# Second attention: ScalarE copies the projected queries and keys twice, GpSimd forms their remainder and the norm's variance

## The chip, the cores and the metric

The kernel runs on one core of a Trainium2 chip. The metric is the device time of one execution in microseconds (us). Three runs of the kernel before took 726.92, 729.52 and 729.8 us, so the median is 729.52 us.

## The reference

An audio tower of two layers works on 16 signals of 4096 samples. A tokenizer turns every signal into 255 windows of 64 samples (the kernel pads the 255 to 256, which makes 32 tiles of 128 tokens x 64 channels). Four blocks follow, each of the form `h = h + f(layernorm(h))`: attention 0, a mixture of 16 experts, attention 1, and a mixture of 8 experts. The change lies in attention 1 and in the layernorm that feeds the last mixture:

```python
def _layernorm(x, axis=-1, eps=1e-05):
    m = jnp.mean(x, axis=axis, keepdims=True)
    v = jnp.var(x, axis=axis, keepdims=True)
    return (x - m) / jnp.sqrt(v + eps)
...
qk = (x @ Wqk.T).reshape(Bb, Nn, 2, Hh, hd)           # 16 signals, 8 heads of 8 channels
patch_score = softmax(einsum('bhnd,bhmd->bhnm', q, k) * scale)
attn = (1.0 - g) * patch_score + g * pos_score[None]
out = einsum('bhnm,bhmd->bhnd', attn, v)
return out @ Wproj.T + bproj
```

## The kernel before, in words

The program is written engine by engine, with semaphores; nothing is scheduled automatically. Attention 1 goes through 16 signals (`b`), and each signal has four units (`p` = 0 to 3) of two heads. A unit passes through one *slot* of each engine's program. Signals 0 to 3 and the last two are written out; on TensorE, ScalarE and VectorE the others run in a loop over pairs of signals, and GpSimd's program is written out in full.

In the slot of unit `p`, each engine does its work in this order:

- TensorE: scores of the next unit (L1597), turned scores of the unit before (L1603), the stacking of a unit three ahead (L1591, from `parts`), the transposed maxima (L1656), and on odd `p` the product with the values (L1613). At `p` = 2 it turns the blend (L1679) and projects queries and keys of signal b+2 into the PSUM area `QK` (L1585). At `p` = 3 it projects the output (L1619) and turns the outputs (L1625); these overwrite columns of `QK`, so TensorE first waits until `QK` has been read.
- VectorE: row maxima of the next unit from PSUM (L2130, 1020 columns), the addition of the maximum to the queries (L2163), and the split of the maxima in two bf16 numbers (L2139, L2140). At `p` = 1 it takes the statistics of a finished signal (L447) and its mean and variance (L451 to L455). At `p` = 3 it forms the remainder of the projected queries and keys (`remains`, L2126) after the maxima, and after the outputs are turned it blends them (L2176, L2177, L2180) and adds the projection of a former signal to the residual (L2187).
- ScalarE: the exponentials (L1988), the copies of stacked queries and keys (L1962, L1964), of the outputs (L1982), and at `p` = 2 the bf16 copy of `QK` (`high`, L1970).
- GpSimd: for signal b the reciprocal root of the variance of signal b-3 (L460), its two scalings (L2399), the padded values (L2389, two copies), the columns of signal b+3 (`fetch`, L2373), the second and third bf16 part of signal b+2 (`split`, L2379 and L2381), and the blend with the positional part (L2394).

Queries and keys are held as three bf16 parts: `parts[:, 0]` is the rounded value, `rest` is the exact remainder in fp32, and the other two parts are split from `rest`. TensorE's stacking of signal b+1 waits for these parts (`s_parts`). The scores area has one buffer: scores of a unit wait for the maxima of the unit before. `Chain` (L66) is a helper that makes an engine wait for its own last instruction.

After the 16 signals, the last norms and the experts follow; there VectorE scales the last three signals itself (L472) while GpSimd still takes the roots.

Of the kernel before, what the change touches and what calls it, by code (L numbers as in the profile page):

```python
# [17 lines left out]
ALU = mybir.AluOpType  # L18
ACT = mybir.ActivationFunctionType
# [7 lines left out]
B, SIG = 16, 4096  # L27
# [7 lines left out]
D = WIN  # L35
# [52 lines left out]
def tower(nc, x, taps, consts, w_raw, gate_b0, w1_01, b1_0, w2_0, b2_0, gamma,  # L88
          split_sel, wpos, wproj, bproj, b1_1, w2_1, b2_1, out):
    with ExitStack() as ctx:  # L90
# [335 lines left out]
        class TileNorm:  # L426
# [3 lines left out]
            def __init__(self, tag, link, work, n):  # L430
                self.link, self.n = link, n
                self.parts = work[:, 0:6 * n].rearrange("p (t s) -> p t s", t=n)
                self.both = work[:, 6 * n:8 * n].rearrange("p (t s) -> p t s", t=n)
                self.var, self.rs, self.nh = (work[:, 8 * n + k * n:9 * n + k * n] for k in range(3))
                self.step = work[:, 11 * n:11 * n + 1]
                self.shift, self.minus, self.eps = (work[:, k * n:k * n + n] for k in (12, 13, 14))
                self.s_half_way = sem(tag + "_norm_shift")
                self.s_var, self.s_rs, self.s_nh = sem(tag + "_norm_var"), sem(tag + "_norm_rsd"), sem(tag + "_minus_half")

# [10 lines left out]
            def variance(self):  # L450
                nc.vector.memset(self.step, 0.0)  # L451
                for t in range(self.n):
                    last = nc.vector.bn_aggr(self.both[:, t], self.parts[:, t])
                self.link(last)
                nc.vector.tensor_tensor(self.var, self.both[:, :, 1], self.eps, ALU.add).then_inc(self.s_var, 1)  # L455

            def root(self, pool, i):

# [1011 lines left out]
        def attention1_and_experts1(block, e0):  # L1470
# [3 lines left out]
            def take(n, dt=F32):  # L1474
# [41 lines left out]
            s_T, s_E, s_v, s_PV, s_O = (sem("L1_" + n) for n in ("turned_scores", "exps", "values_padded", "outputs", "outputs_in_sbuf"))  # L1516
            s_OT, s_otr, s_bl, s_oTp, s_oT, s_y, s_fin = (sem("L1_" + n) for n in (
                "outputs_turned", "turned_outputs_read", "blended", "blend_turned", "blend_in_sbuf", "projected", "added"))
            s_zero = sem("L1_max_zeroed")
            link = chain(nc.vector, "L1_dve")  # L1520
            norm = TileNorm("L1", link, mid[:, 6096:6144], 2)

# [52 lines left out]
            def _(pe):  # L1575
                def project(b, par):
                    pe.wait_ge(s_xs, b + 1)
                    if not isinstance(b, int) or b >= 1:
                        pe.wait_ge(s_rest, b)
                    if not isinstance(b, int) or b >= 4:  # L1580
                        pe.wait_ge(s_otr, b - 3)
                    if not isinstance(b, int) or b >= 5:
                        pe.wait_ge(s_fin, b - 4)
                    for n, kind in enumerate((0, 0, 1)):
                        last = nc.tensor.matmul(QK, w64[:, n, QK1], xs[par][:, kind], start=(n == 0), stop=(n == 2))  # L1585
                    last.then_inc(s_qkp, 1)
# [41 lines left out]
                def slot(j, k, do=("unit", "turned", "pv", "tail")):  # L1628


                    U = 2 * PAIRS * j + k
                    known = isinstance(j, int)
                    par, p = at(k)
                    b = 2 * j + par
                    if "unit" in do and (not known or U + 1 < UNITS):
                        pe.wait_ge(s_q, U + 2)
                        pe.wait_ge(s_k, U + 2)
                        pe.wait_ge(s_max, U + 1)
                        scores(k + 1)
                    if "turned" in do and (not known or U >= 1):  # L1640
                        pe.wait_ge(s_qm, U)
                        if not known or U >= 2:
                            pe.wait_ge(s_E, U - 1)
                        turned_scores(k - 1)
                    if "unit" in do and (not known or U + 3 < UNITS):
                        if p == 1:
                            pe.wait_ge(s_parts, b + 2)
                        pe.wait_ge(s_q, U + 3)
                        pe.wait_ge(s_k, U + 3)
                        stack(at(k + 3)[0], at(k + 3)[1])  # L1650
                    if "unit" in do:
                        pe.wait_ge(s_mhl, U + 1)
                        if p == 0 and (not known or b >= 2):
                            pe.wait_ge(s_otr, b - 1)
                        for tq in range(2):
                            last = nc.tensor.transpose(MT[:, P * tq:P * tq + P], mhl[k % 2][:, tq], ident_b[:])  # L1656
                        last.then_inc(s_mtp, 1)
                    if "pv" in do and p % 2 == 1 and (not known or U >= 3):
                        pe.wait_ge(s_E, U - 1)
                        if p == 3:  # L1660
                            pe.wait_ge(s_v, b + 1)
                        if not known or U >= 5:
                            pe.wait_ge(s_O, PAIRS * j + (k - 3) // 2)
                        outputs(k - 3)
                    if p == 3 and (not known or b >= 1) and "tail" in do:
                        if not known or b + 2 < B:
                            pe.wait_ge(s_rest, b + 3)
                        if "unit" in do:
                            pe.wait_ge(s_qm, U + 1)
                        if not known or b >= 2:  # L1670
                            projected(b)
                        if not known or b <= B:
                            outputs_turn(b, par)
                    if "tail" in do:
                        if p == 2 and (not known or b >= 2):
                            pe.wait_ge(s_bl, b - 1)
                            if not known or b >= 3:
                                pe.wait_ge(s_fin, b - 2)
                            nc.tensor.transpose(BT, blend.rearrange("p t d -> p (t d)"), ident).then_inc(s_oTp, 1)  # L1679
                        if p == 2 and (not known or b + 2 < B):  # L1680
                            project(b + 2, par)
# [275 lines left out]
            def _(act):  # L1957
# [8 lines left out]
                def high(b, par):  # L1966
                    act.wait_ge(s_qkp, b + 1)
                    if not isinstance(b, int) or b >= 2:
                        act.wait_ge(s_st, PAIRS * (b - 1))
                    nc.scalar.activation(parts[par][:, 0], QK, ACT.Copy).then_inc(s_hi, 1)  # L1970

                def slot(j, k, do=("unit", "exp", "o")):
                    U = 2 * PAIRS * j + k
# [144 lines left out]
            def _(dve):  # L2118
                link.eng = dve

                def remains(b, par):

                    dve.wait_ge(s_hi, b + 1)
                    if not isinstance(b, int) or b >= 2:
                        dve.wait_ge(s_parts, b - 1)
                    nc.vector.tensor_tensor(rest[par], QK, parts[par][:, 0], ALU.subtract).then_inc(s_rest, 1)  # L2126

                def maxima(U, k):
                    dve.wait_ge(s_S, U + 1)
                    nc.vector.tensor_reduce(mx[k % 2], S[:, :, :, 0:NW], AX.X, ALU.max).then_inc(s_max, 1)  # L2130
# [19 lines left out]
                def slot(j, k, do=("unit",)):  # L2150
                    U = 2 * PAIRS * j + k
                    known = isinstance(j, int)
                    par, p = at(k)
                    b = 2 * j + par
                    if "unit" in do:
                        if not known or U + 1 < UNITS:
                            maxima(U + 1, k + 1)
                        if p == 3 and (not known or b + 2 < B):
                            remains(b + 2, par)
                        dve.wait_ge(s_mtp, U + 1)  # L2160
                        if not known or U >= 2:
                            dve.wait_ge(s_T, U - 1)
# [1 line left out]
                        if not known or U + 1 < UNITS:  # L2164
                            max_parts(U + 1, k + 1)
                    if p == 1 and (not known or b >= 3):

                        norm.stats(res[:, span(2 * (b - 3), 2)])
                        if not known or b >= 4:
                            dve.wait_ge(s_nx, b - 3)  # L2170
                        norm.variance()
                    if p == 2 and "unit" not in do:
                        scale_twice(b - 3)
                    if p == 3 and (not known or 1 <= b <= B):
# [60 lines left out]
                dve.wait_ge(s_zero, 2)  # L2235
                norm.start()
                dve.wait_ge(e0.s_selb, 1)
                remains(0, 0)
                values_out(4)
                pos_values_scaled(0)  # L2240
                pos_values_scaled(1)
                values_out(5)
                remains(1, 1)
                pos_values_scaled(2)
                values_out(6)
                pos_values_scaled(3)
# [7 lines left out]
                for j in range(2):  # L2254
                    for k in range(2 * PAIRS):
                        slot(j, k)
                per = 2 * (4 + 2 + 2)
                link.loop(lambda j: [slot(j, k) for k in range(2 * PAIRS)], 2, B // 2 - 1, per)
                for k in range(2 * PAIRS):
                    slot(B // 2 - 1, k)  # L2260
# [103 lines left out]
            def _(pool):  # L2364
# [8 lines left out]
                    nc.gpsimd.tensor_copy(xs[par], xab[:, :, b]).then_inc(s_xs, 1)  # L2373

                def split(b, par):
                    pool.wait_ge(s_rest, b + 1)
                    if not isinstance(b, int) or b >= 2:
                        pool.wait_ge(s_st, PAIRS * (b - 1))
# [25 lines left out]
                def slots(b, par):  # L2404
                    known = isinstance(b, int)
                    if not known or b >= 3:
                        norm.root(pool, b - 3)
                        scale_twice(b - 3)
                    if not known or b + 1 < B:
                        pad(b + 1, 1 - par)  # L2410
# [46 lines left out]
                    tl = slice(TC * c, TC * c + TC)  # L2457
                    nc.gpsimd.tensor_tensor(res[:, tl], res[:, tl], x2[:, tl, 0], ALU.add).then_inc(s_with_x, 1)

                norm.root(pool, B - 3)  # L2460
                add_pos(B - 1)
                for c in range(CH - 2):
                    add_x(c)
                norm.root(pool, B - 2)
                norm.root(pool, B - 1)
                for c in range(CH - 2, CH):
                    add_x(c)

# [126 lines left out]
```

## Time and profile before

| | |
|---|---|
| median of three runs | 729.52 us |
| profiled execution | 728.98 us |
| its span, first to last instruction | 727.2 us (1.8 us lie around it) |
| TensorE busy | 631.7 us, 87% |
| VectorE busy | 571.1 us, 79% |
| ScalarE busy | 501.2 us, 69% |
| GpSimd busy | 351.6 us, 48% |
| mean granted TensorE clock | 0.968 of full speed |
| units of attention 1: first to last row maxima | 484.1 to 643.2 us |

Busy shares are averages over stages with different limits. What a change in a stage is worth is read from the chain of waits inside the stage: which instruction ends last before the next one can start.

### The profile page before, as it was taken

To read this page: it belongs to the slowest core of one execution; us is meant where nothing else is said; L and a number is where in the kernel's file an instruction comes from. 1 tells how busy PE (TensorE), PEld (TensorE's weight loads), DVE (VectorE), ACT (ScalarE), POOL (GpSimd) and SP (SyncE) were. 2 spreads that over 40 slices of the span, in tenths; PEclk is the share of its full clock that TensorE was granted. 3 is DMA by queue.
4 is the path that set the end of the run, shared out by engine and by line. 5 is a ranking of instruction groups with operands and counts; after the bars stand their busy time and mean duration, and the time that the engine had idled before them with its cause. 6 is when DMAs were issued, how large, how long until landed. Compare 5 with 4: busy or idle time off the path is not lost.

```text
span 727.2 us, 16349 instructions
## 1 busy us (share of the span) xinstructions
PE 631.7 (87%) x4940; PEld 347.4 (48%) x4940; DVE 571.1 (79%) x1627; ACT 501.2 (69%) x1264; POOL 351.6 (48%) x440
## 2 busy tenths in 40 slices
PE   5548998999999997999999998699898889877895
PEld 4534665566666664222222225355565555554331
DVE  6676786777777776789999989659888888959753
ACT  2746875888888874567777777648777777755552
POOL 1006577778878775523444444725354555423000
PEclk9858999999999999999999999799999999998999
DMA  4030000000000000633333330000000000000011
GB/s 112 1 116 1 1 3 0 0 0 0 0 0 0 0 1 3 205 118 119 117 117 114 108 117 16 2 0 2 2 1 0 0 0 0 1 1 1 11 23 27
DMA packets 22422, 24.37 MB, mean 34 GB/s; under 512 B 12390, under 2 KB 13414, under 8 KB 22118
## 3 DMA queue, kind: packets, MB, share of 16 engines
q1 hardware_dynamic: 20135, 23.31, 10.3%
q10 hardware_dynamic: 2239, 0.49, 0.3%
q8 instruction: 22, 0.36, 0.2%
q14 instruction: 26, 0.21, 0.1%
HBM read 22.48 MB, written 1.31 MB: 33 GB/s over the span
## 4 chain that ended last, share of the span: by engine, by line
PE 51%; DVE 25%; issue 9%; ACT 3%; POOL 2%; DMA 2%; SPq 0%; DVEq 0%; POOLq 0%; ACTq 0%
PE ps L726 8%; PE ps L762 8%; DVE big L1110 6%; PE ps L1591 5%; PE ps L1613 4%; PE ps L720 4%; DVE big L2130 3%; DVE big L1151 3%; PE ps L1597 2%; DVE big L1060 2%; PE ps L712 2%; PE ps L1884 2%; PE ps L708 2%; PE ps L1861 2%; PE ps L1728 1%
## 5 line engine op out<-in xcount | busy, mean ns | idle before, releaser
L1367 POOL TENSOR_TENSOR big<-big 128x1024 f32<-128x1024 f32 x64 | 119.8, 1893 | 47.0 <-DVE big L1171 47.0
L949 ACT ACTIVATE big<-ps,big 128x255 f32<-128x255 f32 x256 | 117.0, 483 | 10.0 <-DVE big L1165 7.5
L911 ACT ACTIVATE big<-ps,b1s 128x512 f32<-128x512 f32 x128 | 80.7, 682 | 29.4 <-PE ps L644 28.3
L1165 DVE TENSOR_REDUCE big<-ps 128x4 f32<-128x1020 f32 x64 | 75.1, 1213 | 26.0 <-PE ps L720 26.0
L1988 ACT ACTIVATE big<-ps 128x1024 f32<-128x1024 f32 x64 | 65.9, 1030 | 33.1 <-PE ps L1603 30.8
L726 PE MATMUL ps<-cst,big 128*128 128x128 f32 x512 | 78.3, 287 | 7.0 <-POOL big L1367 3.0
L2130 DVE TENSOR_REDUCE big<-ps 128x4 f32<-128x1020 f32 x64 | 78.1, 1220 | 6.8 <-DVE res L2187 2.5
L1177 DVE COPY mid<-ps 128x512 f32<-128x512 f32 x96 | 63.5, 686 | 19.0 <-PE ps L726 15.7
L726 PEld LDWEIGHTS ps<-cst,big 128*128 128x128 f32 x512 | 55.5, 143 | 41.5 <-issue 20.8
L644 PE MATMUL ps<-big,wall 64*128 64x512 f32 x256 | 72.1, 640 | 0.4 <-ACT big L882 0.4
L655 PE MATMUL ps<-big,w2s 128*64 128x512 f32 x256 | 69.0, 616 | 2.6 <-DVE big L1151 2.2
L762 PE MATMUL ps<-mid,big 128*64 128x256 f32 (+1 forms) x512 | 69.9, 393 | 0.0
L1151 DVE SCALAR_TENSOR_TENSOR big<-ps,b2s,mid 128x512 f32<-128x512 f32 x64 | 48.0, 749 | 10.3 <-DMA mid<-spread_w 6.8
L949 ACT ACTIVATION_READ_ACCUMULATOR big<-ps,big 128x1 f32 x256 | 55.6, 217 | 0.0
L1591 PE MATMUL ps<-big,selqk 128*128 128x256 bf16 x384 | 52.8, 273 | 0.7 <-ACT big L1964 0.4
L465 POOL TENSOR_TENSOR big<-big 128x4 f32<-128x4 f32 x16 | 16.4, 1028 | 65.0 <-DVE big L455 64.9
L1110 DVE TENSOR_TENSOR big<-big 128x512 f32<-128x512 f32 x56 | 47.1, 841 | 0.0
L937 ACT ACTIVATE big<-ps 128x512 f32<-128x512 f32 x64 | 34.9, 602 | 12.6 <-PE ps L708 10.4
L460 POOL TENSOR_TENSOR mid<-mid 128x2 f32<-128x2 f32 x16 | 11.5, 716 | 61.7 <-DVE mid L455 61.7
L1591 PEld LDWEIGHTS ps<-big,selqk 128*128 128x128 bf16 x384 | 32.7, 97 | 17.1 <-issue 13.5
L1597 PE MATMUL ps<-big 64*128 64x256 bf16 x256 | 25.4, 273 | 17.8 <-DVE big L2130 17.7
L762 PEld LDWEIGHTS ps<-mid,big 128*64 128x64 f32 (+1 forms) x512 | 31.3, 137 | 19.0 <-issue 8.4
(282 smaller groups left out, 1317.7 us busy)
## 6 DMA issues: line engine op xcount, KB each, us to landing
mid<-spread_w SPq DMA_DIRECT2D x128, 128.0 KB, 2.8
mid<-in_split_sel SPq DMA_DIRECT2D x1, 1536.0 KB, 7.5
wall<-in_w SPq DMA_DIRECT2D x1, 1280.0 KB, 6.7
out_tokens<-res SPq DMA_DIRECT2D x16, 56.0 KB, 1.6
cst<-in_consts SPq DMA_DIRECT2D x1, 520.5 KB, 5.0
pexp<-in_w_raw SPq DMA_DIRECT2D x1, 512.0 KB, 5.5
w2s<-in_w SPq DMA_DIRECT2D x1, 512.0 KB, 3.3
mid<-in_taps ACTq DMA_DIRECT2D x1, 320.0 KB, 3.9
```

The costliest lines, as they stand in the source:

```text
L644: last = nc.tensor.matmul(H1(e, j), wst[0][half, f:f + P], xc[q][half], start=True, stop=True)
L655: last = nc.tensor.matmul(Y(e)[D * j:D * j + D], w2s[0][:, 2 * e + j], hid[e % 2][j], start=True, stop=True)
L726: last = nc.tensor.transpose(AT[:, j, c, P * tq:P * tq + P], e_sb[r % 4][:, j, tq, P * c:P * c + P], ident)
L762: last = nc.tensor.matmul(O[D * j:D * j + D, par], val[par][0:n, c, D * h:D * h + D], a_sb[r % 4][0:n, j, c], start=(g == 0 and a == 0 and ...
L911: last = nc.scalar.activation(hid[e % 2][j], H1(e, j), ACT.Relu, bias=b1s[0][:, 2 * e + j:2 * e + j + 1])
L949: last = nc.scalar.activation(e_sb[r % 4][:, jj, tq, 0:NW], S[:, 2 * (r % 2) + jj, tq, 0:NW], ACT.Exp, scale=-1.0, bias=minus[r % 4][:, jj ...
L1110: ins = nc.vector.tensor_tensor(acc[q], acc[q], part[e % 2], ALU.add)
L1151: nc.vector.scalar_tensor_tensor(out=acc[q] if e == 0 else part[e % 2], in0=Y(e), scalar=b2s[:, e:e + 1], in1=cb[e % RING], op0=ALU.add, o ...
L1165: nc.vector.tensor_reduce(minus[r % 4], S[:, 2 * a:2 * a + 2, :, 0:NW], AX.X, ALU.min).then_inc(s_mx, 1)
L1367: nc.gpsimd.tensor_tensor(e_sb[r % 4], e_sb[r % 4], bc(inverse[r % 4].unsqueeze(3), [P, 2, 2, 256]), ALU.mult).then_inc(s_A, 1)
L1591: last = nc.tensor.matmul(out_, selqk[:, 2 * p + n, part], parts[par][:, part], start=(part == 0), stop=(part == 2))
L2130: nc.vector.tensor_reduce(mx[k % 2], S[:, :, :, 0:NW], AX.X, ALU.max).then_inc(s_max, 1)
```

## The change

The bf16 rounding of `QK` stays on ScalarE, which now also copies `QK` in fp32 into `rest` (`s_raw`). The subtraction that forms the remainder moves from VectorE (`remains`, with `QK` read from PSUM) to GpSimd (in place in `rest`, at the head of `split`). TensorE's two waits for `QK` to be free go from `s_rest` to `s_raw`.

VectorE keeps the statistics of the norm (L447), and its memset, two aggregations and the addition of epsilon go. GpSimd takes the six numbers of the statistics per tile and works out mean and variance in eight small instructions ahead of the root. VectorE's wait for `s_nx` moves from the middle of the `p` = 1 slot to its head. At the end of the stage the three `norm.root` calls become `norm.variance_and_root`.

```diff
+            def stats_alone(self, tiles):
+                for t in range(self.n):
+                    last = nc.vector.bn_stats(self.parts[:, t], tiles[:, t])
+                last.then_inc(self.s_var, 1)
+
+            def variance_and_root(self, pool, i, link):
+                pool.wait_ge(self.s_var, i + 1)
+                even, odd = self.parts[:, :, 1:3], self.parts[:, :, 4:6]
+                nc.gpsimd.tensor_tensor(self.apart, even[:, :, 0], odd[:, :, 0], ALU.subtract)
+                nc.gpsimd.tensor_tensor(self.both[:, :, 0], even[:, :, 0], odd[:, :, 0], ALU.add)
+                link(nc.gpsimd.tensor_tensor(self.var, even[:, :, 1], odd[:, :, 1], ALU.add))
+                nc.gpsimd.tensor_scalar(self.both[:, :, 0], self.both[:, :, 0], 0.5, None, ALU.mult)
+                nc.gpsimd.tensor_scalar(self.var, self.var, 1.0 / D, EPS, ALU.mult, ALU.add)
+                link(nc.gpsimd.tensor_tensor(self.apart, self.apart, self.apart, ALU.mult))
+                link(nc.gpsimd.tensor_scalar(self.apart, self.apart, 0.25, None, ALU.mult))
+                link(nc.gpsimd.tensor_tensor(self.var, self.var, self.apart, ALU.add))
+                nc.gpsimd.tensor_tensor(self.rs, self.var, self.nh, ALU.pow).then_inc(self.s_rs, 1)
...
@@ TensorE: project, and the tail of slot p = 3
-                        pe.wait_ge(s_rest, b)
+                        pe.wait_ge(s_raw, b)
...
-                            pe.wait_ge(s_rest, b + 3)
+                            pe.wait_ge(s_raw, b + 3)
@@ ScalarE: high
                     nc.scalar.activation(parts[par][:, 0], QK, ACT.Copy).then_inc(s_hi, 1)
+                    if not isinstance(b, int) or b >= 2:
+                        act.wait_ge(s_parts, b - 1)
+                    nc.scalar.activation(rest[par], QK, ACT.Copy).then_inc(s_raw, 1)
@@ VectorE
-                def remains(b, par):
...
-                    nc.vector.tensor_tensor(rest[par], QK, parts[par][:, 0], ALU.subtract).then_inc(s_rest, 1)
...
+                    if p == 1 and (not known or b >= 4):
+                        dve.wait_ge(s_nx, b - 3)
                     if "unit" in do:
                         if not known or U + 1 < UNITS:
                             maxima(U + 1, k + 1)
-                        if p == 3 and (not known or b + 2 < B):
-                            remains(b + 2, par)
...
                     if p == 1 and (not known or b >= 3):
-                        norm.stats(res[:, span(2 * (b - 3), 2)])
-                        if not known or b >= 4:
-                            dve.wait_ge(s_nx, b - 3)
-                        norm.variance()
+                        norm.stats_alone(res[:, span(2 * (b - 3), 2)])
@@ GpSimd: split, slots
                 def split(b, par):
+                    pool.wait_ge(s_raw, b + 1)
+                    nc.gpsimd.tensor_tensor(rest[par], rest[par], parts[par][:, 0], ALU.subtract).then_inc(s_rest, 1)
                     pool.wait_ge(s_rest, b + 1)
...
-                        norm.root(pool, b - 3)
+                        norm.variance_and_root(pool, b - 3, link_p)
```

## Rows read from the trace of the kernel before

**Rows 1.** Stretches: us, then busy us (instructions) of PE, PEld, DVE, ACT, POOL; clock.
```profile
545.00:565.90 20.90, 18.22 (x215) 11.98 (x213) 18.07 (x56) 15.51 (x33) 9.96 (x18) 1.00 0.00 0
```
**Rows 2.** Chain that ended last, 552 to 566 us: start, length, engine and line.
```profile
553.01 1.00 PE ps L1613 x16
554.02 0.42 PE ps L1619 x2
554.43 0.45 PE ps L1625 x4
...
555.20 0.18 DVE big L2177
...
556.11 1.23 DVE big L2130
```
**Rows 3.** Timeline of VectorE, 545 to 580 us: start, length, engine, line, shapes.
```profile
549.33 0.36 DVE L447 BATCH_NORM_STATS2 mid<-res 128x6 f32 x2
...
550.11 1.22 DVE L2130 TENSOR_REDUCE big<-ps 128x4 f32<-128x1020 f32 x1
...
551.44 0.17 DVE L2139 TENSOR_TENSOR big<-big 128x4 bf16<-128x4 f32 x1
...
553.07 0.41 DVE L2126 TENSOR_TENSOR big<-ps,big 128x256 f32<-128x256 f32 x1
...
553.80 0.50 DVE L2140 TENSOR_TENSOR big<-big 128x4 bf16<-128x4 f32 x1
554.91 0.26 DVE L2176 RECIPROCAL big<-ps 128x16 f32<-128x16 f32 x1 [0.62 <-PE ps L1625]
```
**Rows 4.** Timeline of TensorE, 545 to 572 us.
```profile
549.62 0.40 PE L1597 MATMUL ps<-big 64*128 64x256 bf16 x4
...
558.02 0.83 PE L1591 MATMUL ps<-big,selqk 128*128 128x256 bf16 x6
```
**Rows 5.** Timeline of GpSimd: one row at 459 us, then one signal's work.
```profile
458.98 0.20 POOL L467 TENSOR_TENSOR big<-big 128x4 f32<-128x4 f32 x1
...
550.26 0.72 POOL L460 TENSOR_TENSOR mid<-mid 128x2 f32<-128x2 f32 x1 [4.62 <-DVE mid L455]
551.08 1.58 POOL L2399 TENSOR_SCALAR big<-res,mid 128x128 f32<-128x128 f32 x2
552.72 0.41 POOL L2389 COPY mid<-vall 128x64 f32<-128x64 f32 x2
553.07 0.61 POOL L2373 COPY big<-cols_area 128x512 bf16<-128x512 bf16 x1
553.65 0.61 POOL L2379 TENSOR_TENSOR big<-big 128x256 bf16<-128x256 f32 x1
554.34 0.67 POOL L2381 TENSOR_TENSOR big<-big 128x256 bf16<-128x256 f32 x1
```
**Rows 6.** Groups of GpSimd by line: count, busy us, mean ns, idle before.
```profile
L1409 POOL TENSOR_SCALAR small<-big 128x8 f32<-128x8 f32 x1 | 0.2, 238 | 0.1
```
**Rows 7.** Timeline of ScalarE, 545 to 580 us.
```profile
551.98 0.41 ACT L1970 ACTIVATE big<-ps 128x256 bf16<-128x256 f32 x1
...
555.47 1.02 ACT L1988 ACTIVATE big<-ps 128x1024 f32<-128x1024 f32 x1 [1.00 <-PE ps L1603]
```
**Rows 8.** Who waited for whom, 518 to 640 us: total us, times, longest.
```profile
PEld ps L1619 <- DVE big L2126: 4.5, 11, 0.4
```
**Rows 9.** Timeline of all engines, the end of the stage.
```profile
642.23 0.40 PE L1597 MATMUL ps<-big 64*128 64x256 bf16 x4
...
643.22 1.22 DVE L2130 TENSOR_REDUCE big<-ps 128x4 f32<-128x1020 f32 x1
...
665.30 0.35 DVE L447 BATCH_NORM_STATS2 mid<-res 128x6 f32<-128x64 f32 x2
...
667.64 0.60 DVE L472 TENSOR_SCALAR big<-res,mid 128x128 f32<-128x128 f32 x2
...
670.26 1.29 DVE L2322 TENSOR_TENSOR big<-big,ps 128x512 f32<-128x512 f32 x2 [0.19 <-PE ps L1874]
```

More of the change, by code:

```diff
@@ L435, in __init__ @@
                 self.step = work[:, 11 * n:11 * n + 1]
-                self.shift, self.minus, self.eps = (work[:, k * n:k * n + n] for k in (12, 13, 14))
+                self.shift, self.minus, self.eps, self.apart = (work[:, k * n:k * n + n] for k in (12, 13, 14, 15))
                 self.s_half_way = sem(tag + "_norm_shift")
@@ L1518, in attention1_and_experts1 @@
                 "outputs_turned", "turned_outputs_read", "blended", "blend_turned", "blend_in_sbuf", "projected", "added"))
-            s_zero = sem("L1_max_zeroed")
+            s_zero, s_raw = sem("L1_max_zeroed"), sem("L1_qk_copied")
             link = chain(nc.vector, "L1_dve")
@@ L2119, in _ @@
                 link.eng = dve
-                def remains(b, par):
-                    dve.wait_ge(s_hi, b + 1)
-                    if not isinstance(b, int) or b >= 2:
-                        dve.wait_ge(s_parts, b - 1)
-                    nc.vector.tensor_tensor(rest[par], QK, parts[par][:, 0], ALU.subtract).then_inc(s_rest, 1)
                 def maxima(U, k):
@@ L2237, in _ @@
                 dve.wait_ge(e0.s_selb, 1)
-                remains(0, 0)
                 values_out(4)
@@ L2242, in _ @@
                 values_out(5)
-                remains(1, 1)
                 pos_values_scaled(2)
@@ L2256, in _ @@
                         slot(j, k)
-                per = 2 * (4 + 2 + 2)
+                per = 2 * (4 + 2)
                 link.loop(lambda j: [slot(j, k) for k in range(2 * PAIRS)], 2, B // 2 - 1, per)
@@ L2458, in add_x @@
                     nc.gpsimd.tensor_tensor(res[:, tl], res[:, tl], x2[:, tl, 0], ALU.add).then_inc(s_with_x, 1)
-                norm.root(pool, B - 3)
+                norm.variance_and_root(pool, B - 3, link_p)
                 add_pos(B - 1)
@@ L2463, in _ @@
                     add_x(c)
-                norm.root(pool, B - 2)
-                norm.root(pool, B - 1)
+                norm.variance_and_root(pool, B - 2, link_p)
+                norm.variance_and_root(pool, B - 1, link_p)
                 for c in range(CH - 2, CH):
```

## The prediction

> **What bounds the kernel now.** I read the page's chain first. Attention 1 spans 160 of the 727 us, so I then cut the stage out by stretches. Over two signals of steady state, 20.9 us, TensorE is busy for 18.2 us, VectorE for 18.1, ScalarE for 15.5 and GpSimd for 10.0 [rows 1]. By these shares VectorE looks like a bound, and work taken from it looks like time won. The chain says where that holds. Over one signal it runs through TensorE alone, from the second unit's scores to the turned outputs at 554.88 us: value product, output projection and turning follow each other without a gap (553.01 + 1.00, 554.02 + 0.42, 554.43 + 0.45) [rows 2]. Only then does it cross to VectorE: reciprocal, its product with the gate (L2177, 555.20 us), blend, residual, and the row maxima at 556.11 us, whose end frees the scores area [rows 2]. So VectorE's work counts in one place of a signal, the 2.5 us from the turned outputs to the end of these maxima. Elsewhere it has slack: it stood idle for 0.62 us before the reciprocal, until TensorE had turned the outputs [rows 3].
>
> **The change part by part.** Below, S is the end of the statistics of a signal, 549.33 + 0.36 = 549.69 us [rows 3].
>
> *Remainder off VectorE.* It goes 14 times in the slots of `p` = 3 (and twice before the units start), at 0.41 us each (L2126). It stands between the maxima and the idle 0.62 us [rows 3], so its time turns into more idle time: gain 0. TensorE's projection no longer waits for it, but that projection already follows the value product without a gap [rows 2]: gain 0, upper bound in the rivals.
>
> *Variance off VectorE.* Between the statistics' end and the next maxima lie 0.42 us (549.69 to 550.11) [rows 3]. Those maxima could not have begun earlier: the scores that they read end at 549.62 + 0.40 = 550.02 us [rows 4], so at most 0.09 us of it is real, and the maxima's reader is later still. Gain 0. The last signal differs, since it stacks and projects nothing more: its scores end at 642.63 us and the maxima start at 643.22 us [rows 9]. Of these 0.59 us the variance is worth 0.4. Gain 0.4 us, once.
>
> *Second copy on ScalarE.* A copy like the first, 0.41 us (L1970), pushed in ahead of an exponential and the copies of the next stacked unit. The next exponential but one has waited 1.00 us for TensorE [rows 7], which covers it. Without that cover it would cost 0.41 x 14 = 5.7 us; with it 0. Its wait for `s_parts` concerns a signal split two signals earlier and is long met. TensorE's wait for `QK` ends sooner (the copy is done about 552.7 us, the subtraction ended at 553.48).
>
> *Variance on GpSimd.* Five products or sums and three scalings of 2 numbers per row, then the root. The nearest rows are a sum of 4 numbers, 0.20 us (L467) [rows 5], and a scaling of 8 numbers, 0.24 us [rows 6]. The far end is the root itself, 0.72 us for 2 numbers (L460) [rows 5], but that is the power. I take 5 x 0.20 + 3 x 0.24 = 1.72 us. Four of them are waited for; a wait costs 0.08 us (554.26 to 554.34) [rows 5], together 0.32. Four are not, and overlap their successor: the two padding copies take 0.41 us, but the next instruction starts 0.35 us after the first, so 0.06 each, together 0.24 [rows 5]. That is 1.80 us, and 6.4 us by the far end. GpSimd starts 0.08 after S, adds 1.80 and 0.72, and has its root at S + 2.60. Before, it stood idle for 4.62 us waiting for the variance, so GpSimd has the room.
>
> *Remainder on GpSimd.* From the root's end to L2379 were 2.67 us (550.98 to 553.65) [rows 5]. There the subtraction now begins: S + 5.27 = 554.96 us. Its form is closest to L2381, 0.67 us, so it ends at 555.63. The two splits follow with 0.08 + 0.61 and 0.08 + 0.67, and the parts are ready at S + 7.38 = 557.07 us. TensorE needs them for the stacking at 558.02 us [rows 4]: 0.95 us to spare, cost 0.
>
> *Where GpSimd now meets VectorE.* This is the term that I don't set to 0. L2140 has two inputs in SBUF. It took 0.50 us at 553.80, while L2379 ran on GpSimd until 554.26, and ended 0.04 us after it, where its twin L2139 takes 0.17 [rows 3, 5]. So a VectorE sum of two SBUF operands waits for a GpSimd sum that runs at its start. Today that stall falls into VectorE's idle time. L2177, the product on the chain at 555.20, also reads two SBUF operands, and GpSimd's subtraction now runs from 554.96 to 555.63. L2177 would end at 555.67 instead of 555.38: 0.29 us. Depending on how far GpSimd is at that moment it lies between 0 and 0.54 us (a sum that has just begun: 0.67 + 0.04 - 0.17). I take 0.25, a little under the point value because the small instructions have half the numbers of the rows that price them. Signals 3 to 13 have both a variance and a split: 11 x 0.25 = 2.8 us (0 to 5.9).
>
> Not every GpSimd instruction stalls: L2139 took its 0.17 us at 551.44, in the middle of the scalings of 551.08 to 552.66 [rows 3, 5]. The Trainium skill states a wider rule (SBUF — State Buffer, "Who interferes with whom"): a VectorE instruction with two SBUF inputs contends with any GpSimd instruction that reads SBUF, and the one that starts first holds the port to its end. The trace agrees for sums and differs for the scalings. By the wide rule L2177 would also wait if the fetch (a copy) ran there instead, so being later than my estimate would not save GpSimd from the collision; by the rows that is undecided.
>
> *VectorE's moved wait.* `s_nx` at the head of the `p` = 1 slot holds the maxima, the addition, their split and the next statistics. The scalings that it waits for end at about S + 4.3, 554.0 us; the slot begins close to 558 us. Cost 0.
>
> *The end of the stage.* The statistics of signal 14 end at 665.65 us; the root then comes at 668.3, where VectorE wanted to scale at 667.64 [rows 9]: it waits some 0.7 us. Until its next fixed point, 670.26, where it waited 0.19 us for TensorE [rows 9], VectorE saves one variance (about 0.4). What is left, 0.1 us, is taken as 0 (bounds 0 and 0.7).
>
> **The sum.** 2.8 - 0.4 = +2.4 us. Against the profiled execution, 728.98 us (span 727.2 and 1.8 around it), this gives 731.4. That execution lies 0.5 us below the median of the runs shown, 729.52, so a median of 731.9.
>
> **The rivals.**
> - *The freed VectorE time counts.* For it: the weight loads of the output projection waited 4.5 us in total for the remainder, 11 times [rows 8], and VectorE is busy for 86% of the stretch [rows 1]. Against it: the matrix products behind these loads start without a gap [rows 2]. If all of it came back, with no collision: 729.5 - 4.5 - 0.4 = 724.6 us.
> - *Nothing meets.* If the small instructions run some 0.3 us faster together, the subtraction ends before L2177 begins and the next sum has not started: 729.5 - 0.4 = 729.1 us.
> - *The collision is met in full, the slower end.* L2177 meets a sum just begun, in every signal: 11 x 0.54 - 0.4 = +5.5, 735.0 us. It decides from about 0.4 us a signal. For it: GpSimd now works in one unbroken row from S to S + 7.4, so something always runs at L2177's place (S + 5.5). Against it: the phase has to fit. The Trainium skill's rule above, by which copies hold the port too, makes this more likely than the rows alone.
> - *The parts come late.* If the eight small instructions take 0.40 us each, GpSimd needs 8 x 0.48 = 3.84 us instead of 1.80. The parts then come at S + 9.4, 1.1 us after TensorE wants them, in 11 signals: 729.5 + 12 = 741.5 us. It decides once the eight exceed 2.75 us. Against it: L467 with 0.20 us.
>
> **How the numbers follow.** Forecast 731.9 us, chance 0.50, its own range 729.9 to 733.5. Nothing meets, 729.1: 0.16. Freed time counts, 724.6: 0.12. Full collision, 735.0: 0.15. Late parts, 741.5: 0.07. A range of 727.5 to 736.0 us leaves out the first rival's core and the last, 0.19 together. A measurement of this kernel can tell 0.5%, 3.65 us, from no change, so below 725.9 is faster and above 733.2 slower. Faster: 0.12. Slower: 0.15 + 0.07 and a tail of the forecast, 0.24. Same: 0.64.
>
> **What would show it.** L2176 idle before it grows from 0.6 to about 0.9 us or more (the freed time turned into waiting). L2177 takes 0.3 to 0.7 us instead of 0.18 in signals 3 to 13, and the scores of the third unit wait longer for their maxima. L460 ends at about S + 2.6, and the eight instructions take about 0.2 us each. The stacking L1591 never waits for GpSimd's parts. The prediction is wrong if L2177 keeps its 0.18 us and the period shrinks, if TensorE waits for `s_parts`, or if TensorE begins to wait for ScalarE's copies (L1962, L1964) in front of the scores.

## The result, and the profile after

The changed kernel takes 735.64 us (median of five runs, 733.93 to 736.55); the kernel before took 729.29 us in runs on the same chip (726.92 to 729.8). The ratio is 1.0096, 95% interval 1.0071 to 1.0122: slower by about 1%. The profiled execution took 736.55 us, its span is 733.4 us, 6.2 more than before.

The page of the kernel after, busy time of the engines:

```profile
PE 641.0 (87%) x4940; PEld 349.4 (48%) x4940; DVE 560.2 (76%) x1547; ACT 505.2 (69%) x1280; POOL 387.9 (53%) x584
```

VectorE has 11 us less work than before, GpSimd 36 more. The difference lies in attention 1: from the first to the last row maxima (now L2145, 483.72 to 649.31 us) it takes 165.6 us where it took 159.2. Stretches of the kernel after (columns as in [rows 1]):

```profile
545.00:565.90 20.90, 17.59 (x207) 11.04 (x204) 16.90 (x44) 15.43 (x33) 13.49 (x34) 1.00 0.00 0
...
566.00:570.00 4.00, 2.28 (x22) 1.39 (x21) 2.69 (x6) 2.02 (x5) 3.30 (x7) 1.00 0.00 0
570.00:574.00 4.00, 3.95 (x32) 2.02 (x32) 2.45 (x9) 1.77 (x3) 0.50 (x3) 0.57 0.00 0
...
594.00:598.00 4.00, 4.00 (x35) 1.86 (x34) 2.45 (x7) 2.41 (x5) 2.02 (x9) 0.57 0.00 0
```

The first row answers to [rows 1]: VectorE 1.2 us less, GpSimd 3.5 us more, TensorE less busy. The last two are new: twice in the stage the granted clock drops to its lower level (1.2 in place of 2.4 GHz) for some 3.4 us, which makes 0.57 of full speed over a stretch of 4 us.

Chain of the kernel after, the crossing to VectorE that [rows 2] showed, one signal:

```profile
555.03 0.42 PE ps L1638 x2
555.45 0.45 PE ps L1644 x4
555.92 0.27 DVE big L2187
556.22 0.71 DVE big L2188
...
557.64 1.23 DVE big L2145
```

L2188 is the product that was L2177: 0.71 us where it was 0.18. Timeline of VectorE after, answering to [rows 3], and one later signal:

```profile
550.31 0.36 DVE L459 BATCH_NORM_STATS2 mid<-res 128x6 f32 x2
...
551.08 1.22 DVE L2145 TENSOR_REDUCE big<-ps 128x4 f32<-128x1020 f32 x1 [0.40 <-PE ps L1616]
...
555.92 0.26 DVE L2187 RECIPROCAL big<-ps 128x16 f32<-128x16 f32 x1 [1.23 <-PE ps L1644]
556.22 0.70 DVE L2188 TENSOR_TENSOR big<-big,tail 128x16 f32<-128x16 f32 x1
...
579.63 0.17 DVE L2188 TENSOR_TENSOR big<-big,tail 128x16 f32<-128x16 f32 x1
```

Timeline of GpSimd after, answering to [rows 5]:

```profile
550.76 0.20 POOL L466 TENSOR_TENSOR mid<-mid 128x2 f32<-128x2 f32 x1 [3.12 <-DVE mid L459]
550.91 0.20 POOL L467 TENSOR_TENSOR mid<-mid 128x2 f32<-128x2 f32 x1
551.06 0.20 POOL L468 TENSOR_TENSOR mid<-mid 128x2 f32<-128x2 f32 x1
551.35 0.24 POOL L469 TENSOR_SCALAR mid<-mid 128x2 f32<-128x2 f32 x1
551.65 0.19 POOL L470 TENSOR_SCALAR mid<-mid 128x2 f32<-128x2 f32 x1
551.91 0.20 POOL L471 TENSOR_TENSOR mid<-mid 128x2 f32<-128x2 f32 x1
552.19 0.22 POOL L472 TENSOR_SCALAR mid<-mid 128x2 f32<-128x2 f32 x1
552.50 0.20 POOL L473 TENSOR_TENSOR mid<-mid 128x2 f32<-128x2 f32 x1
552.77 0.73 POOL L474 TENSOR_TENSOR mid<-mid 128x2 f32<-128x2 f32 x1
553.61 1.60 POOL L2410 TENSOR_SCALAR big<-res,mid 128x128 f32<-128x128 f32 x2
...
555.63 0.62 POOL L2382 COPY big<-cols_area 128x512 bf16<-128x512 bf16 x1
556.21 0.67 POOL L2386 TENSOR_TENSOR big<-big 128x256 f32<-128x256 f32 x1
556.97 0.61 POOL L2390 TENSOR_TENSOR big<-big 128x256 bf16<-128x256 f32 x1
...
578.95 0.67 POOL L2386 TENSOR_TENSOR big<-big 128x256 f32<-128x256 f32 x1
```

Read the two timelines side by side. GpSimd's subtraction L2386 starts at 556.21 us and ends at 556.88; VectorE's product starts 0.01 us later and ends at 556.92. The fetch L2382 also still runs at that start (to 556.25). In the later signal the subtraction is over at 579.62 us, the product starts at 579.63 and takes its 0.17 us. All 16 products of that line in one row (minimum, median, maximum in ns):

```profile
L2188 DVE TENSOR_TENSOR big<-big,tail x16: 174/400/704, 503.5 to 661.3; 128x16 f32<-128x16 f32 x16
```

In eight signals it took 0.62 to 0.70 us. In five of them the fetch is over and the subtraction has run for 0.07 us when the product starts; in the other three the fetch still runs, as above. The scores of the unit behind wait for it, TensorE after:

```profile
559.01 0.40 PE L1616 MATMUL ps<-big 64*128 64x256 bf16 x4 [1.26 <-DVE big L2145]
570.05 0.40 PE L1616 MATMUL ps<-big 64*128 64x256 bf16 x4 [1.74 <-DVE big L2145]
...
592.93 0.40 PE L1616 MATMUL ps<-big 64*128 64x256 bf16 x4 [1.74 <-DVE big L2145]
```

Behind each of the last two waits the granted clock falls (the stretches from 570 and 594 us above).

What this adds up to is seen in the time from one signal's maxima to the next signal's, signals 4 to 14, worked out from the starts of every fourth row of maxima (the third line is an experiment, below):

```
before        10.29 10.38 10.56 10.27 10.59 10.27 10.59 10.27 10.59 10.27 10.21
after         10.75 10.81 11.03 10.80 12.61 10.28 12.55 10.23 11.04 10.80 10.25
turned again  10.74 10.79 11.02 10.79 11.03 10.78 11.03 10.77 11.03 10.78 10.25
```

Six signals are 0.43 to 0.53 us longer (mean 0.48): the product alone. Two are 2.0 us longer: the product, and 1.5 us of slow clock. The signals right behind these two are unchanged: there the product came behind the subtraction (579.63 us) or behind the first split (602.41 us) and took 0.17 us. The last signal's maxima take 0.42 us less (8.23 us to 7.81). 8 x 0.48 + 2 x 1.5 - 0.4 = +6.4 us.

### The profile page after: what moved, and what is told of

Read it like the earlier page. It is cut to its first block, busy times and chain, and to the rows that moved or that the text cites. A ratio compares the mean times of both kernels' runs of the same rounds, so it can differ in the third digit from the quotient of the medians.

```text
span 733.4 us, 16390 instructions
## 1 busy us (share of the span) xinstructions
PE 641.0 (87%) x4940; PEld 349.4 (48%) x4940; DVE 560.2 (76%) x1547; ACT 505.2 (69%) x1280; POOL 387.9 (53%) x584
## 4 chain that ended last, share of the span: by engine, by line
PE 55%; DVE 24%; issue 8%; ACT 3%; POOL 2%; DMA 1%; DVEq 0%; SPq 0%; POOLq 0%; ACTq 0%
PE ps L745 8%; PE ps L781 8%; DVE big L1129 5%; PE ps L1610 5%; PE ps L1632 4%; PE ps L739 4%; DVE big L2145 3%; PE ps L663 3%; DVE big L1170 2%; PE ps L1616 2%; PE ps L1903 2%; PE ps L674 2%; PE ps L1880 2%; PE ps L727 2%; PE ps L731 2%
## 5 line engine op out<-in xcount | busy, mean ns | idle before, releaser
L2145 DVE TENSOR_REDUCE big<-ps 128x4 f32<-128x1020 f32 x64 | 78.0, 1219 | 14.9 <-PE ps L1616 9.6
L663 PE MATMUL ps<-big,wall 64*128 64x512 f32 x256 | 74.3, 658 | 0.4 <-ACT big L901 0.4
L674 PE MATMUL ps<-big,w2s 128*64 128x512 f32 x256 | 70.8, 631 | 1.6 <-DVE big L1170 1.2
L739 PE MATMUL ps<-big 32*128 32x256 f32 x512 | 36.7, 400 | 1.9 <-ACT big L968 1.7
```

Of the source, the lines that this page charges most:

```text
L663: last = nc.tensor.matmul(H1(e, j), wst[0][half, f:f + P], xc[q][half], start=True, stop=True)
L674: last = nc.tensor.matmul(Y(e)[D * j:D * j + D], w2s[0][:, 2 * e + j], hid[e % 2][j], start=True, stop=True)
```

## The experiments

Ratios are to the kernel before, with 95% intervals; beside the first four experiments it took 728.27 us, beside the next four 728.62, beside the last four 727.73. My theory: the whole loss hangs on one 0.17-us instruction that reads two SBUF operands while GpSimd runs a sum. Its rival: GpSimd's added work, or the second copy, holds the pipeline elsewhere.

**One operand out of SBUF.** The kernel after, the reciprocal's result kept in PSUM.

```diff
-            rinv = work[:, 8:24].rearrange("p (t h) -> p t h", t=2)
+            rinv = ps[:, 7, 384:400].rearrange("p (t h) -> p t h", t=2)
```

> The changed kernel, only that VectorE's reciprocal of the softmax sums is written to PSUM, so that its product with the gate (0.63 to 0.70 us in the changed kernel, 0.17 undisturbed) has one SBUF operand in place of two. All of GpSimd's and ScalarE's added work stays. Port theory (the product waits for a GpSimd sum, and the longer TensorE waits that follow let the clock fall twice): the product takes 0.17 to 0.20 us in all 16 signals, the period of a signal is again 10.3 to 10.6 us, median 728.5 to 730.5 us. Rival theory (GpSimd's longer work or ScalarE's second copy delays TensorE, and the stretched product is only where the wait shows): the median stays at 734 to 736 us.

Measured: 727.99 us, ratio 0.9996 (0.9976 to 1.0015). GpSimd and VectorE, and all 16 products:

```profile
552.68 0.67 POOL L2386 TENSOR_TENSOR big<-big 128x256 f32<-128x256 f32 x1
...
552.69 0.17 DVE L2188 TENSOR_TENSOR big<-ps,tail 128x16 f32<-128x16 f32 x1
...
L2188 DVE TENSOR_TENSOR big<-ps,tail x16: 173/174/175, 501.1 to 652.5; 128x16 f32<-128x16 f32 x16
```

The product again starts 0.01 us behind the subtraction, and takes 0.17 us. With nothing else altered, the whole 1% is gone and the stage is back at 159.2 us. The rival falls. The Trainium skill says (SBUF — State Buffer, "Who interferes with whom") that a VectorE instruction with at most one SBUF input, outside the modes that use two ports, does not contend with GpSimd; these rows agree.

**Each half of the change alone, and the copy alone.** First the remainder moves and the norm stays on VectorE, then the reverse; last the kernel before with ScalarE's second copy into a scratch tile that nobody reads.

```diff
@@ remainder only
-                norm.variance_and_root(pool, B - 3, link_p)
+                norm.root(pool, B - 3)
...
@@ norm only
-                    nc.gpsimd.tensor_tensor(rest[par], rest[par], parts[par][:, 0], ALU.subtract).then_inc(s_rest, 1)
...
@@ copy only
+                    nc.scalar.activation(scratch[par], QK, ACT.Copy).then_inc(s_raw, 1)
```

> Half of the change: ScalarE copies twice and GpSimd subtracts, but mean and variance stay on VectorE. Port theory: GpSimd's last split then runs from about 555.1 to 555.8 us (scale of the trace before) and the product at 555.2 us meets it in signals 3 to 13, 0.4 us each: median 733 to 735 us. Rival theory (the eight small instructions are what is too slow): at most 730.5 us.

> The other half: GpSimd works out mean and variance, the remainder stays on VectorE. The first split then begins 5.5 us after the statistics, within 0.05 us of the product. Port theory: signals in which the split begins first have a product of 0.6 to 0.7 us, the others 0.17, and the median lies between 728.5 and 734 us in proportion (0.45 us for each stretched product). Rival theory (the eight small instructions are what is too slow): 734 to 736 us whatever the product takes.

> The kernel before with only ScalarE's second copy added (into a scratch area that nobody reads; VectorE's subtraction waits for it as well). Port theory: ScalarE's 0.26 us net in a signal is covered by its wait for TensorE, 729 to 730 us. Rival theory (ScalarE's copy is on the path): 14 x 0.26 = 3.6 us more, 733 us.

Measured: remainder only 734.96 us, 1.0087 (1.0061 to 1.0113); norm only 734.61, 1.0086 (1.0053 to 1.0119); copy only 727.62, 1.0002 (0.998 to 1.0024). All products of remainder only, one collision of norm only, and all products of copy only:

```profile
L2189 DVE TENSOR_TENSOR big<-big,tail x16: 174/489/591, 504.0 to 660.1; 128x16 f32<-128x16 f32 x16
```
```profile
555.20 0.61 POOL L2396 TENSOR_TENSOR big<-big 128x256 bf16<-128x256 f32 x1
...
555.22 0.62 DVE L2194 TENSOR_TENSOR big<-big,tail 128x16 f32<-128x16 f32 x1
```
```profile
L2181 DVE TENSOR_TENSOR big<-big,tail x16: 174/174/176, 503.1 to 654.5; 128x16 f32<-128x16 f32 x16
```

Either half costs nearly the whole, so the two are not additive: each shifts GpSimd's row by a different amount, and another of its sums lands on the product. In remainder only it is the second split, in nine signals (0.49 to 0.59 us), in norm only the first split in eight signals and the second in one (0.56 to 0.63 us). The clock fell once in the stage of the first and twice in that of the second. Norm only lies in the range that its expectation gave to the rival, the eight small instructions. But its product is stretched, and remainder only, which has none of the eight, is as slow; so the rival does not hold. ScalarE's copy costs nothing that the interval shows, as the prediction had it.

**Moving only the place.** Three kernels: after, with a memset of 256 numbers ahead of the padding; after, with the split directly behind the root; and before, with none of the change but two memsets of 640 numbers behind the scalings.

```diff
@@ GpSimd later (after)
+                        link_p(nc.gpsimd.memset(idle, 0.0))
...
@@ split first (after)
+                    if not known or b + 2 < B:
+                        split(b + 2, par)
                     if not known or b >= 3:
...
@@ before, later
+                        for _ in range(2):
+                            link_p(nc.gpsimd.memset(idle, 0.0))
```

> The kernel after with one GpSimd memset of 256 numbers between the scalings and the padding, which moves everything behind it some 0.4 us later; then the fetch, a copy of 128x512 bf16, should run when VectorE's product with the gate (L2188 in the kernel after) starts, and the subtraction only some 0.4 us later. If only GpSimd's sums hold the product back: the product takes 0.17 us in all signals, about 728 to 729 us, +0.0%. If a copy that is running holds it too: 0.3 to 0.6 us in most signals, 732 to 735 us. If the cost were GpSimd's amount of work and not its meeting with one instruction, more work would cost more: 736 us or above.

> The kernel after with GpSimd's order changed: the split (subtraction and two splits) directly behind the root, then the scalings, the padding and the fetch. The product with the gate then starts beside the scalings or the padding, not beside a sum. If the collision with GpSimd's sums is the whole cost: the product takes 0.17 us in all signals and the stage its 159.2 us, 727.5 to 729.5 us, same as the kernel before. If scalings with two inputs or padding copies hold it as well: 0.3 to 0.6 us in most signals, 732 to 736 us. If the earlier parts or the later scalings matter by themselves, TensorE or VectorE waits for them, which no theory here expects.

> The kernel before, with no part of the change, but with two GpSimd memsets of 640 numbers behind the scalings, which move its two split sums some 1.4 us later, so that L2379 runs when VectorE's product (L2177) starts. If the place of GpSimd's sums is the cause: the product takes 0.4 to 0.7 us in signals 3 to 13 and the kernel about 731 to 735 us though nothing of the change is in it. If the cause is the change's work (more GpSimd work on data, the second copy): no change, 728.3 us.

Measured: GpSimd later 731.87 us, 1.0041 (1.0018 to 1.0065); split first 727.49, 0.9991 (0.9964 to 1.0018); before, later 732.78, 1.0054 (1.0028 to 1.0079). GpSimd and VectorE in these three, in that order:

```profile
554.55 0.61 POOL L2383 COPY big<-cols_area 128x512 bf16<-128x512 bf16 x1
555.13 0.67 POOL L2387 TENSOR_TENSOR big<-big 128x256 f32<-128x256 f32 x1
...
554.78 0.40 DVE L2189 TENSOR_TENSOR big<-big,tail 128x16 f32<-128x16 f32 x1
```
```profile
552.68 1.60 POOL L2410 TENSOR_SCALAR big<-res,mid 128x128 f32<-128x128 f32 x2
...
553.02 0.18 DVE L2188 TENSOR_TENSOR big<-big,tail 128x16 f32<-128x16 f32 x1
```
```profile
556.00 0.61 POOL L2380 TENSOR_TENSOR big<-big 128x256 bf16<-128x256 f32 x1
...
556.15 0.49 DVE L2178 TENSOR_TENSOR big<-big,tail 128x16 f32<-128x16 f32 x1
```

First: the product starts 0.23 us into the fetch, a copy, and ends at 555.18, 0.02 after it. So copies hold it too. Second: 0.34 us into the scalings it takes 0.18 us, and the change costs nothing. So it is in ten of the signals 3 to 13; in the eleventh the product starts earlier in a scaling and takes 0.32 us (last section). In signal 1, which starts beside the fetch, it takes 0.58. Third: the kernel before becomes slow by the same means, with no more work on data: 0.38 to 0.58 us in all signals 3 to 13. The place decides, not the work. The Trainium skill's rule in the same section is that two SBUF inputs contend with a GpSimd instruction that reads SBUF. It agrees here for sums and copies; for the scalings with a pointer operand it differs in ten signals, and in the eleventh the product is held, but not to the scaling's end.

**The clock.** The kernel after, with the maxima's transposes issued five times in place of once in each signal's slot of unit 0 (the expectation says it unclearly): TensorE works where it would wait.

```diff
-                        for tq in range(2):
+                        for tq in range(2) if p != 0 else 5 * (0, 1):
```

> The kernel after, with the transposes of the maxima issued five times in place of once in three of the four slots... of a signal that stand at unit 0: eight more matrix products of 128 columns each, in the place where TensorE waits for the maxima. The collision stays: the product takes 0.6 to 0.7 us. If the granted clock fell because TensorE's wait grew from 1.5 to 1.74 us, the wait is now shorter, the clock stays at 1.0 from 520 to 640 us, and the two periods of 12.6 us become 11 us: about 733 to 735 us, unless the longer work comes onto the chain. If the falls have another cause, they stay, and the time is 736 us or more.

Measured: 733.87 us, 1.0072 (1.0045 to 1.0099). All of the stage's middle in the kernel after and in this one, then this one's product:

```profile
520.00:640.00 120.00, 103.24 (x1156) 65.05 (x1155) 91.86 (x240) 86.29 (x186) 80.05 (x195) 0.97 0.00 0
```
```profile
520.00:640.00 120.00, 107.32 (x1263) 70.30 (x1264) 93.75 (x244) 88.17 (x191) 81.50 (x200) 1.00 0.00 0
...
556.18 0.68 DVE L2188 TENSOR_TENSOR big<-big,tail 128x16 f32<-128x16 f32 x1
```

The collisions stay and are ten now, the clock stays full, and the two periods of 12.6 us are 11.0 and 11.0 (third line of the list above). So 1.5 us of each belonged to the clock. That the added transposes kept the clock up is not shown by this one execution, since other kernels with long waits had no fall either (last section). The medians, 733.87 and 735.64 us, come from different sessions and their ratios overlap; the profile carries the point, not the times.

**The product taken out.** The ones column of the values, from which TensorE forms the softmax sum, holds 1 / (1 - gate); the reciprocal then gives the gated inverse at once. In both kernels.

```diff
-                        link(nc.vector.reciprocal(rinv, by_head[:, :, :, HS - 1]))
-                        link(nc.vector.tensor_tensor(rgate, rinv, omg, ALU.mult))
+                        link(nc.vector.reciprocal(rgate, by_head[:, :, :, HS - 1]))
...
+                    link_p(nc.gpsimd.tensor_copy(v1[n][:, :, :, HS - 1], per_gate))
```

> The kernel before with the product (L2177) taken out: the ones column of the values, from which TensorE forms the softmax sum, holds 1 / (1 - gate) instead, so that VectorE's reciprocal gives the gated inverse directly. If this place is on the chain, as the prediction says, a signal gets 0.18 us and a wait of 0.12 shorter, 0.30 us (reciprocal at 554.91 to blend at 555.50 now, to 555.20 then): 14 x 0.30 = 4.2, about 724 us. If the place has slack, no change, 728.6 us.

> The kernel after with the same fold: the instruction that meets GpSimd's subtraction is gone, and the remaining sums of the place have an input in PSUM. If the meeting with this one product is all that the change costs: the same time as the kernel before with the fold, about 724 us, and the clock stays at 1.0 from 520 to 640 us. If the blend and the residual are held as well: 728 us or more.

Measured: before folded 724.34 us, 0.9947 (0.9925 to 0.9968); after folded 725.17, 0.9964 (0.9946 to 0.9983). Their stages, by the starts of the first and the last maxima, before folded and then after folded:

```profile
L2131 DVE TENSOR_REDUCE big<-ps x64: 1205/1220/1222, 481.1 to 637.2; 128x4 f32<-128x1020 f32 x64
```
```profile
L2146 DVE TENSOR_REDUCE big<-ps x64: 1204/1220/1222, 483.5 to 638.8; 128x4 f32<-128x1020 f32 x64
```

3.0 us of 159.2 come off the stage of before, some 0.2 us a signal, less than the 0.30 expected. Both beat both kernels, and with the meeting place gone the change is neither gain nor loss (the intervals overlap). In the stage it is even 0.8 us shorter (155.3 against 156.1), too little to tell in the times.

**The maxima ahead of product, blend and residual.** In both kernels, VectorE's next maxima go between reciprocal and product.

```diff
                         link(nc.vector.reciprocal(rinv, by_head[:, :, :, HS - 1]))
+                        if not known or 1 <= b < B - 1:
+                            maxima(U + 2, k + 2)
```

> The kernel before with VectorE's order changed in one place: the row maxima that follow product, blend and residual go between reciprocal and product, so these three leave the chain. The scores that they read end at 555.20 us, the maxima start at 556.11: up to 0.86 us a signal, 14 x 0.86 = 12 us, 717 us, if TensorE's chain takes all of it. If VectorE, busy for 9.04 us of a signal and then without its idle time, becomes the bound (product, blend and residual now stand between these maxima and the next): about half, 722 to 724 us.

> The kernel after with the same change of order. The product may still be held by GpSimd's subtraction, but off the chain of these maxima. If the collision costs only because the product stands on the chain: no more than the kernel before with this order, within 2 us. If VectorE has become the bound there, its freed 0.82 us a signal (remainder and variance) count at last: 2 to 6 us faster than the kernel before with this order. If the collision costs wherever the product stands: 5 us slower than it.

Measured: before 733.22 us, 1.0073 (1.0047 to 1.0099); after 731.03, 1.0043 (1.0025 to 1.0062). A miss: both slower than the kernel before. The waits of the first, 518 to 640 us, one of them on TensorE's timeline, and all products of the second:

```profile
PE ps L1656 <- DVE big L2182: 9.8, 11, 1.0
```
```profile
556.38 0.27 PE L1656 MATMUL ps<-ident_b,big 128*128 128x128 bf16 x2 [0.97 <-DVE big L2182]
```
```profile
L2190 DVE TENSOR_TENSOR big<-big,tail x16: 162/176/247, 503.5 to 655.6; 128x16 f32<-128x16 f32 x16
```

A second engine waits for the end of the blend (L2182): the program holds TensorE's transposed maxima L1656 until then (`s_otr`); they go to other columns of PSUM than the blend reads. Put behind the maxima, the blend made TensorE wait there instead. The stage of the first takes 161.6 us, 2.4 more than that of the kernel before; the rest of its 5.5 us is not explained.

The changed kernel no longer loses against its partner, but this pair does not test a collision off the chain: the product took 0.16 to 0.25 us, so it hardly met a sum. Its median is 2.2 us lower, at the edge of the range given to "VectorE has become the bound", with overlapping intervals. The stages do not bear that out: 161.6 and 161.2 us, and the last signal alone is 0.5 us shorter. Inside the signals VectorE's freed time won nothing there either.

## Why the prediction was wrong

**The term that failed** is "Where GpSimd now meets VectorE". The mechanism was right, the size was not: 0.25 us a signal were taken, 0.48 were measured (mean of the six signals without a slow clock). The step behind it: GpSimd's eight small instructions were priced at 1.80 us and its root's end at S + 2.60. The single prices held (0.19 to 0.24 us each, 1.65 in sum where 1.72 was taken), and so did the four waits (0.33 for 0.32). But of the four instructions that were to overlap their successors, 0.24 us in all, only L466 and L467 did (0.05 each); behind L469 and L470 lay gaps of 0.06 and 0.07 us. So first start to root took 2.01 us (550.76 to 552.77), and the root ended at S + 2.83 (S = 550.67). The subtraction started not at S + 5.27, 0.24 us ahead of the product, but at S + 5.54, 0.01 ahead (0.07 in five of the eight signals). That is the rival "collision met in full", 735.0 us, to which I gave 0.15. An error of 0.27 us in a sum of some five us chose between the two. With prices that uncertain, the whole length was as likely as half of it. That the rival's 735.0 lies so near 735.64 is partly luck: it had eleven meetings of 0.54 us and no slow clock.

**What was missed**: that the longer wait can be followed by a slower clock, twice 1.5 us in the profiled execution; the sum had no term for it. Three of the eleven signals did not meet, two of them right behind the slow clock, which took 3 x 0.48 = 1.4 us off again. So of the some 4 us between the forecast's +2.4 and +6.4, the size of a meeting makes 11 x (0.48 - 0.25) = 2.5, and the clock less the meetings that did not occur 3.0 - 1.4 = 1.6. Only the profiled execution shows this split; the four others took 733.93 to 736.17 us, and how often their clock fell in the stage is not on record.

**What held.** The remainder and the variance off VectorE won nothing in the changed kernel: the idle time before the reciprocal grew from 0.62 us [rows 3] to 1.23, the same work as waiting. The last signal's 0.4 us came. ScalarE's copy was free (copy only). TensorE never waited for the parts. "Nothing meets" (729.1 us) is what split first and the PSUM operand made of the change: 727.5 and 728.0, both the same as before within their intervals. That rival's condition was added up wrongly, without harm to its time: 0.3 us earlier, the subtraction would end at 555.33 us, 0.13 into the product, which would still end where it does. "The freed time counts" was seen nowhere beyond the 0.4 us by which the folded stage is shorter inside its signals.

## What to carry to other kernels

Work that is moved to GpSimd has to be placed against VectorE's instructions with two SBUF inputs on the chain, in time, to a tenth of a microsecond; if the phase can't be priced that finely, count the full length of the GpSimd instruction. The cure is cheap: one operand in PSUM, or GpSimd's order changed so that something harmless runs at that moment, or the exposed instruction folded away. And before an instruction on the chain is moved back, look for every engine that waits for its end: the next in line may not be the only one.

## What the runs showed of the hardware that I had not expected

Where a GpSimd copy or sum holds VectorE's sum to its own end, a scaling with a pointer operand that has run for 0.34 us leaves it alone (0.18 us at 553.02, inside the scalings of 552.68 to 554.28). One that has just begun holds it for a part. In "split first" a product that starts 0.15 us into the scalings takes 0.32 us:

```profile
584.05 1.61 POOL L2410 TENSOR_SCALAR big<-res,mid 128x128 f32<-128x128 f32 x2
...
584.20 0.32 DVE L2188 TENSOR_TENSOR big<-big,tail 128x16 f32<-128x16 f32 x1
```

In the kernel after, L2155 takes 0.34 us at 565.28 in the same way, 0.13 us into the second scaling, where 0.18 is its time undisturbed.

In the kernel after, four waits of 1.73 or 1.74 us for the maxima lie in the stage; behind two of them the granted clock was at half for some 3.4 us, behind the other two it stayed full. In the kernel before these waits reach 1.50 us, and it never fell there. Four waits of 1.70 to 1.75 us in "before, later" had no fall behind them, the longest of them this:

```profile
548.14 0.40 PE L1598 MATMUL ps<-big 64*128 64x256 bf16 x4 [1.75 <-DVE big L2131]
```

So the long wait is not enough by itself, and what decides between the two cases stays open.
